# Crosswise high and low parts for the head selection, a feature-major router, and a new order in a one-core transformer block

**Trace summary.** How to read it: one execution, slowest core, us unless ns; L and a number is a source line. 1 busy time by engine, 2 the same in 40 slices (tenths; PEclk the granted TensorE clock), 3 DMA queues, 4 the chain that set the end, 5 groups by cost and what they waited for, 6 DMA issues and landing times.

```text
span 203.8 us, 4397 instructions
## 1 busy us (share of the span) xinstructions
PE 187.6 (92%) x1590; PEld 139.9 (69%) x1590; DVE 147.7 (72%) x376; ACT 137.8 (68%) x296; POOL 112.5 (55%) x125
## 2 busy tenths in 40 slices
PE   7899999999999999679999899999887989798994
PEld 7688666897647698556767667676665666573993
DVE  5764736258417498997989998799977898957515
ACT  4362399620766906668978779988775878599631
POOL 1222398534203432874589867598775797976010
PEclk9996999999999999999999999999999999999999
DMA  5991000000000261402154421455121652100002
GB/s 171 373 407 74 2 0 2 3 0 0 0 0 16 61 150 34 103 6 52 31 127 108 103 52 42 98 123 108 47 59 23 130 119 52 43 0 3 2 0 103
DMA packets 7413, 14.39 MB, mean 71 GB/s; under 512 B 1504, under 2 KB 2016, under 8 KB 7392
## 3 DMA queue, kind: packets, MB, share of 16 engines
q1 hardware_dynamic: 7392, 14.12, 26.1%
HBM read 5.20 MB, written 0.52 MB: 28 GB/s over the span
## 4 chain that ended last, share of the span: by engine, by line
PE 58%; DVE 20%; issue 7%; POOL 5%; ACT 4%; DMA 3%; SPq 2%; ACTq 0%; POOLq 0%; DVEq 0%
PE banks L580 5%; DVE guard L999 4%; PE banks L511 4%; PE banks L512 4%; PE banks L674 4%; PE banks L425 4%; PE banks L771 4%; DVE hat L865 3%; PE banks L691 3%; DMA diag<-slots 3%; PE banks L635 3%; PE banks L694 3%; PE banks L643 2%; POOL rstd L1234 2%; PE banks L645 2%
## 5 line engine op out<-in xcount | busy, mean ns | idle before, releaser
L1277 POOL TENSOR_TENSOR arena<-arena 128x512 f16<-128x512 f32 x64 | 73.7, 1173 | 28.0 <-ACT arena L1172 28.0
L1169 ACT ACTIVATE arena<-banks 128x512 f32<-128x512 f32 x64 | 39.6, 619 | 9.0 <-PE banks L694 9.0
L999 DVE TENSOR_REDUCE guard<-banks 128x4 f32<-128x512 f32 x64 | 40.1, 682 | 5.8 <-PE banks L674 5.4
L1172 ACT ACTIVATE arena<-banks 128x512 f16<-128x512 f32 x64 | 40.0, 625 | 0.0
L691 PE MATMUL banks<-diag,slots 128*128 128x512 f32 x64 | 30.6, 478 | 2.8 <-DVE guard_t L1009 2.4
L694 PE MATMUL banks<-guard_t,head_sel 128*128 128x128 bf16 x256 | 25.4, 222 | 0.0
L694 PEld LDWEIGHTS banks<-guard_t,head_sel 128*128 128x128 bf16 x256 | 14.5, 98 | 11.6 <-issue 9.8
L674 PE MATMUL banks<-diag,slots 128*128 128x512 f32 x64 | 20.4, 425 | 2.2 <-DMA diag<-slots 1.0
L1107 ACT ACTIVATE arena<-banks,abias 128x128 f32<-128x128 f32 x56 | 15.7, 404 | 8.8 <-PE banks L512 8.8
L1232 POOL TENSOR_SCALAR var_eps<-moments 128x4 f32<-128x4 f32 (+1 forms) x11 | 2.5, 229 | 28.5 <-DVE moments L854 25.4
L1158 ACT CAST slots<-banks 128x512 fp32r<-128x512 f32 x24 | 13.2, 605 | 5.8 <-PE banks L645 5.8
(11 more groups left out here) (167 smaller groups left out, 402.3 us busy)
## 6 DMA issues: line engine op xcount, KB each, us to landing
diag<-slots SPq DMA_DIRECT2D x48, 128.0 KB, 2.4
diag<-slots SPq DMA_DIRECT2D x32, 64.0 KB, 2.0
hidden_sb<-in_hidden_w_dram SPq DMA_DIRECT2D x1, 768.0 KB, 8.8
layer_sb<-in_layer_dram SPq DMA_DIRECT2D x1, 768.0 KB, 10.5
late_sb<-in_late_dram SPq DMA_DIRECT2D x1, 640.0 KB, 10.7
hidden_sb<-in_hidden_w_dram SPq DMA_DIRECT2D x1, 580.5 KB, 6.6
res<-in_x_dram SPq DMA_DIRECT2D x2, 256.0 KB, 4.2
arena<-in_ctx_turned_dram SPq DMA_DIRECT2D x1, 512.0 KB, 5.2
```

The lines of the kernel that those rows point to most:

```text
L999: dve.tensor_reduce(guard[:, i % 2, c * HC:(c + 1) * HC], by_batch(bank(("scores", i, c))), AX_X, ALU.max, negate=True).then_inc(S["scores ...
L1169: act.activation(pf[:, n % PR, :], bank(("probs1", i, c)), ACT.Exp, scale=SCALE1)
L1172: act.activation(ph[:, i % 2, c, :], bank(("probs1", i, c)), ACT.Exp, scale=SCALE1)\
L1277: pool.tensor_tensor(pl[:, i % 2, c, :], pf[:, n % PR, :], ph[:, i % 2, c, :], ALU.subtract)\
```

**Timings so far.**

| | before |
|---|---|
| median of 3 runs | 204.79 us (203.68 to 205.26) |
| the profiled execution's own time | 205.56 us |
| its span in the trace | 203.8 us |
| PE busy | 187.6 us (92%) |
| DVE busy | 147.7 us (72%) |
| ACT busy | 137.8 us (68%) |
| POOL busy | 112.5 us (55%) |

**Task.**

```python
# layer 0
nx = _layer_norm(x); weights = softmax((nx @ Wq) @ (ctx @ Wk).T * H**-0.5)
evidence = weights @ (ctx @ Wv)
combined = concat([nx, evidence, anchor])            # 3 * 128 features
router_probs = softmax(combined @ router_W + router_b)          # 3 experts
h = silu(einsum('btc,ecr->bter', combined, e_w1) + e_b1)        # 256 wide, each expert
routed = sum((h @ e_w2 + e_b2) * router_probs, experts)
g = sigmoid(silu(combined @ gate_w1 + gate_b1) @ gate_w2 + gate_b2)
x = x + g * (routed @ out_w + out_b)
# layer 1: self-attention, cross-attention with ctx, MLP
q, k, v = split(modulate(_ln(x)) @ W_qkv + b_qkv)               # 16 heads of 8
x = x + gate_a * (softmax(q @ k.T * 8**-0.5) @ v @ W_proj + b_proj)
x = x + (cross-attention of _ln(x) with _ln(ctx)) @ W_cproj + b_cproj
x = x + gate_m * (gelu(modulate(_ln(x)) @ W_mlp1 + b_mlp1) @ W_mlp2 + b_mlp2)
```

**Change tried.**

- Selection: of a head group, one half of the partitions now holds the high part and the other half the low part (`high_low`, crosswise), so that one product with 128 rows replaces two. ScalarE and VectorE make these halves with two instructions of 64 partitions for each projection instead of one of 128 each.
- Router: its logits are made with the 3 weight columns stationary and 512 tokens moving, get their bias on VectorE, and are turned back by four transposes for each half. The anchor's part of it is one product instead of nine.
- The constants of VectorE are written by a step of their own, behind the norms of layer 0.
- The gate's tanh and the gated sum stay in PSUM; the bank is held until `delta` has read it.
- The transfer of the turned context is split in two halves.
- The lists START, ITEM, SIDE_WORK and END are ordered anew throughout.

```diff
-    ("stats", 0), ("v0_out", 0), ("warm", 6), ("kq_w",), ("kq_w_out",), ("norm", 0), ("stats", 1), ("hat_out", 0),
+    ("stats", 0), ("v0_out", 0), ("hat_out", 0), ("warm", 6), ("kq_w_out",), ("kq_w",), ("warm", 4), ("v0", 0),
...
+    ("hidden", 1, 0), ("norm", 4), ("hidden_out", 1, 1), ("router_p", 1), ("consts",), ("values_out", 0),
...
-    (2, 6): [("proj", 2), ("proj", 3), ("values", 3), ("sel", 2, 0), ("sel_out", 2, 0), ("sel", 2, 1),
-        ("proj_out", 3), ("sel", 2, 2)],
...
+    (2, 4): [("proj_out", 2, 0), ("proj_out", 2, 1), ("proj_out", 3, 0), ("sel_out", 2, 0), ("proj_out", 3, 1)],
+    (2, 6): [("proj", 2)],
+    (2, 7): [("proj", 3), ("sel_out", 2, 1), ("sel_out", 2, 2), ("sel_out", 2, 3), ("values", 3)],
...
-        slot_sel = sb("slot_sel", [P, 4, NC, HC, 4, D], F32R)
+        slot_sel = sb("slot_sel", [P, 2, NC, HC, 4, D], F32R)
...
-        high = sb("high", [P, 2, HN], F32R)
-        low = sb("low", [P, 2, HN], F32R)
+        high_low = sb("high_low", [P, 2, 2, HN], F32R)
...
+        logit_t = arena0[:, 5120:5632]
...
-                at = o[:, (MH + 1) * NB:(MH + 1 + E) * NB].rearrange("p (b e) -> p b e", e=E)
-                pe.matmul(at, col("router_b").to_broadcast([P, P]), ident[:, 0:E].unsqueeze(1)
-                          .to_broadcast([P, NB, E]), start=True, stop=False)
-                for b in range(NB):
-                    last = pe.matmul(at[:, b, :], cols_of("cond")[:, b:b + 1].to_broadcast([P, P]), rw[:, 2, :],
-                                     start=False, stop=(b == NB - 1))
-                last.then_inc(S["anchor_made"], 1)
+                pe.matmul(o[0:E, (MH + 1) * NB:(MH + 2) * NB], rw[:, 2, :], c, start=True, stop=True)\
+                    .then_inc(S["anchor_made"], 1)
...
+            def router_(g):
+                combined_ready(g)
+                o = claim(("router", g), "router_ready", g + 1, ALL)
+                pair(o[0:E, :], lambda k: rw[:, k, :], g).then_inc(S["router_made"], 1)
+
             def probs_(g):
-
-                combined_ready(g)
+                after(S["router_ready"], g + 1)
                 o = claim(("probs", g), "probs_centered", g + 1, ALL)
                 for j in range(HB):
-                    at = o[:, j * E:(j + 1) * E]
-                    pe.matmul(at, tok(x_hat_t, g * HB + j), rw[:, 0, :], start=True, stop=False)
-                    last = pe.matmul(at, tok(ev_t, g * HB + j), rw[:, 1, :], start=False, stop=True)
+                    last = pe.transpose(o[:, j * E:(j + 1) * E], logit_t[0:E, j * P:(j + 1) * P], ident[0:E, 0:E])
                 last.then_inc(S["probs_t_made"], 1)
...
-                o = claim(("gate2", g), "gate_tanh", g + 1, ALL)
+                o = claim(("gate2", g), "res_ready", res_turn["delta", g], ALL)
...
-                k = 2 if HEADS[n][0][0] == "k" else 0
+                k = int(HEADS[n][0][0] == "k")
                 after(S["vec_const"], 1)
-                after(S["low_ready"], n + 1)
+                after(S["low_ready"], 2 * n + 1 + c // 2)
                 reader = ("slots_rest", 3 * n + c) if c else ("slots_first", n + 1)
                 o = claim(("sel", n, c), *reader, ALL)
-                pe.matmul(o, slot_sel[:, k, c].rearrange("p j s d -> p (j s d)"), high[:, n % 2, :],
-                          start=True, stop=False)
-                pe.matmul(o, slot_sel[:, k + 1, c].rearrange("p j s d -> p (j s d)"), low[:, n % 2, :],
-                          start=False, stop=True).then_inc(S["sel_made"], 1)
+                pe.matmul(o, slot_sel[:, k, c].rearrange("p j s d -> p (j s d)"), high_low[:, n % 2, c // 2, :],
+                          start=True, stop=True).then_inc(S["sel_made"], 1)
...
-            link(dve.memset(slot_sel[:].rearrange("p a c j s d -> p (a c j s d)").bitcast(F32), 0.0))
-            dve.memset(guard[:], 0.0)
-            dve.memset(guard_t[:], 0.0)
-            dve.memset(vals[:, :, :, :, 3 * D:VW].rearrange("p a b h o -> p (a b h o)"), 1.0)
-            dve.wait_ge(S["ident_made"], 1)
-            src = ident[:, :].rearrange("p (c j d) -> p c j d", c=NC, j=HC)
-            for a, slots in enumerate(((0, 2), (1, 3), (0, 1), (2, 3))):
-                for s in slots:
-                    last = dve.tensor_copy(slot_sel[:, a, :, :, s, :], src)
-            last.then_inc(S["vec_const"], 1)
+            def consts_(_):
+
+                link(dve.memset(slot_sel[:].rearrange("p a c j s d -> p (a c j s d)").bitcast(F32), 0.0))
+                dve.memset(guard[:], 0.0)
+                dve.memset(guard_t[:], 0.0)
+                dve.memset(vals[:, :, :, :, 3 * D:VW].rearrange("p a b h o -> p (a b h o)"), 1.0)
+                dve.wait_ge(S["ident_made"], 1)
+                for r in range(2):
+                    src = ident[rows_of[r], r * 2 * HC * D:(r + 1) * 2 * HC * D].rearrange("p (c j d) -> p c j d", c=2, j=HC)
+                    for t in range(2):
+                        for k, slots in enumerate(((0, 2), (0, 1)) if r == t else ((1, 3), (2, 3))):
+                            for s in slots:
+                                last = dve.tensor_copy(slot_sel[rows_of[r], k, 2 * t:2 * t + 2, :, s, :], src)
+                last.then_inc(S["vec_const"], 1)
...
-                dve.tensor_copy(rbias[:], o[:, (MH + 1) * NB:(MH + 1 + E) * NB].rearrange("p (b e) -> p b e", e=E))
+                dve.tensor_scalar(rbias[:], o[0:E, (MH + 1) * NB:(MH + 2) * NB], col("router_b")[0:E], None, ALU.add)
...
+            def router_(g):
+                dve.wait_ge(S["router_made"], g + 1)
+                if g == 0:
+                    dve.wait_ge(S["abias_ready"], 1)
+                if g:
+                    dve.wait_ge(S["probs_t_made"], g)
+                dve.tensor_tensor(by_batch(logit_t[0:E, :]), by_batch(bank(("router", g))[0:E, :]),
+                                  rbias[:, g * HB:(g + 1) * HB].unsqueeze(2).to_broadcast([E, HB, P]), ALU.add)\
+                    .then_inc(S["router_ready"], 1)
...
-                link(dve.tensor_tensor(small3[:, 2], o, rbias[:, g * HB:(g + 1) * HB], ALU.add))
-                link(dve.tensor_reduce(smalls[:, 0, :], small3[:, 2], AX_X, ALU.max))
-                dve.tensor_tensor(small3[:, 0], small3[:, 2], smalls[:, 0, :].unsqueeze(2).to_broadcast([P, HB, E]),
+                link(dve.tensor_reduce(smalls[:, 0, :], o, AX_X, ALU.max))
+                dve.tensor_tensor(small3[:, 0], o, smalls[:, 0, :].unsqueeze(2).to_broadcast([P, HB, E]),
...
-                link(dve.scalar_tensor_tensor(out=d, in0=by_batch(gate[g]), scalar=1.0, in1=d,
-                                              op0=ALU.add, op1=ALU.mult))
-                dve.tensor_tensor(t, t, d, ALU.add).then_inc(S["res_ready"], 1)
+                o = by_batch(bank(("gate2", g)))
+                link(dve.scalar_tensor_tensor(out=o, in0=o, scalar=1.0, in1=d, op0=ALU.add, op1=ALU.mult))
+                dve.tensor_tensor(t, t, o, ALU.add).then_inc(S["res_ready"], 1)
...
-            def proj_(n):
-                dve.wait_ge(S["high_ready"], n + 1)
-                dve.scalar_tensor_tensor(out=low[:, n % 2, :], in0=bank(("proj", n)), scalar=head_bias(n),
-                                         in1=high[:, n % 2, :].bitcast(F32), op0=ALU.add, op1=ALU.subtract)\
-                    .then_inc(S["low_ready"], 1)
+            def proj_(n, t):
+
+                at = rows_of[t]
+                dve.wait_ge(S["high_ready"], 2 * n + t + 1)
+                dve.scalar_tensor_tensor(out=high_low[rows_of[1 - t], n % 2, t, :], in0=bank(("proj", n))[at, :],
+                                         scalar=head_bias(n)[at, :], in1=high_low[at, n % 2, t, :].bitcast(F32),
+                                         op0=ALU.add, op1=ALU.subtract).then_inc(S["low_ready"], 1)
...
-                act.activation(gate[g], bank(("gate2", g)), ACT.Tanh, scale=0.5).then_inc(S["gate_tanh"], 1)
+                act.activation(bank(("gate2", g)), bank(("gate2", g)), ACT.Tanh, scale=0.5).then_inc(S["gate_tanh"], 1)
...
-            def proj_(n):
+            def proj_(n, t):
+
+                at = rows_of[t]
                 act.wait_ge(S["proj_made"], n + 1)
                 if n >= 2:
                     act.wait_ge(S["sel_made"], NC * (n - 1))
-                act.activation(high[:, n % 2, :], bank(("proj", n)), ACT.Identity, bias=head_bias(n))\
-                    .then_inc(S["high_ready"], 1)
+                act.activation(high_low[at, n % 2, t, :], bank(("proj", n))[at, :], ACT.Identity,
+                               bias=head_bias(n)[at, :]).then_inc(S["high_ready"], 1)
...
-                    (ctx_t, ctx_turned, "ctx_turned_in"), (res[:, HB:NB, :], x[1], "x_in1"),
+                    (half(ctx_t, 0), ctx_turned[:, 0:HN], "ctx_turned_in0"),
+                    (half(ctx_t, 1), ctx_turned[:, HN:], "ctx_turned_in1"), (res[:, HB:NB, :], x[1], "x_in1"),
```

(122 more changed lines are left out.)

98 lines of the change are left out of this document (22 added, 76 removed), and 16 rows, old and new, of the table END.

**Estimate beforehand.** TensorE was taken to bound the kernel up to about 75 us, TensorE and VectorE both nearly full in the attention items; 204.8 - 6.0 (first part) + 0.5 (items) gave 199.3 us, range 195.0 to 203.5 us.

**Effect.** Slower: a run takes 1.2% more time than it did.

The changed kernel took 207.31 us (median of 4 executions, 206.60 to 211.78) against 204.62 us for the kernel before: 1.0124 of its time, with an interval of 1.0066 to 1.0181. The span of the profiled execution grew from 203.8 to 205.7 us.

The account below looks back on a forecast made before the run.

Parts of the forecast that it names:

- The start: First part, before the attention items: constants 1.5, anchor 1.9, clock 0.7, projections 2.3 us gained, router 0.4 lost; 6.0 us gained.
- the 1.5 us counted for it: Ahead of the first norm: constants moved away, 1.5 us of earlier start, the transfer of x bounding the rest.
- Another term: Granted clock of 0.83 in 10 to 20 us, where the anchor's small products run: 0.7 us back.
- The step that failed: Attention items: 7.0 us of TensorE goes, VectorE gets 4.0 us; likeliest 0.5 us lost, between 2 gained and 3 lost.
- The rival named in the prediction: VectorE's 4.0 us whole in the items, clock dip moved, some 5 us of waits: 208 us; slower by over 1%: 0.08.

Follow-up runs that it names:

- a variant without this dip: The changed kernel with 10, 8 and 12 idle products on TensorE in three waits for a norm; 204.78 us, 0.9963 of the time before.

**Why the prediction was wrong.**

The forecast was 199.3 us, 5.3 us faster; the changed kernel took 207.3 us, 2.7 us slower.

**The main cause** is the crosswise selection. With it alone put back, all else of the change kept, the attention items took 97.2 us instead of 103.9, the clock held at 1.000, and the kernel took 202.4 us. Two of its effects are seen: ScalarE and VectorE get 16 instructions for every 8, and at full clock the kernels with these extra instructions took 2 to 3 us longer than those without; and TensorE's clock fell three times in the items, for 3.4, 3.4 and 6.8 us, each time during a wait for a norm or within 1.5 us behind it. How the loss divides between the two stays open. One profiled execution of each kernel gives a first reading: without the extra instructions, but with single products and three dips, the items were 3.6 us longer than with the selection put back, and with the extra instructions another 3.1 us longer, one of the dips then being 6.8 instead of 3.4 us.

**The start, forecast as 6.0 us gained, gave 4.6 us** up to the first attention result: the constants behind the norms, the anchor's small products gone, eight selection passes less. Moving the constants was worth more than the 1.5 us counted for it: the first norm began at 3.44 instead of 5.52 us, when x had landed. Another term missed: 0.7 us was to come back from the clock's dip between 10 and 20 us, but that dip stayed, at 0.83 of full speed over these 10 us before and after. It came behind the anchor's products (12.5 to 14.3 us), with TensorE counted busy for 9.93 of the 10 us; in an execution of a variant without this dip the first result came another 2.1 us sooner.

**The step that failed is the attention items.** It said that 7.0 us of TensorE passes go, that six instructions of 0.66 us come to VectorE, and that the difference is lost in waits, at 0.5 us of loss, with 3 us as the worst. The loss was 6.5 us. It took the passes for time that could be set against VectorE's, and it left out what their absence does to the clock.

First, in the items the runs show no time given back by the passes, and the clock fell without them. TensorE already stood still for 1.2 to 3.0 of every 25 us between 75 and 175 us of the kernel before, waiting for other engines, and a pass taken away ahead of such a wait doesn't end it sooner. Where the passes were few, the clock fell: 0.958 to 0.983 in the changed kernel, 0.966 to 0.983 with single products on parts made by one instruction each. Where they were all there, it held at 1.000 (selection put back) or at 0.982 to 1.000 (every product issued twice); the kernel before, with the new order of instructions, had 0.975 to 0.992, but in its profiled execution the dips came ahead of the first attention result. Idle products, whose results nobody reads, in three waits for a norm brought it to 0.998 or 1.000 and the time to 204.8 us. At half the clock the same work of TensorE behind the last of these norms took 6.3 us instead of 3.8.

What that adds to the kernel isn't fixed. Filling the waits took nothing from the changed kernel when it ran at 203.7 to 205.9 us and some 3 us when it ran at 206.6 to 207.5 us; from the kernel with single products on parts made by one instruction it took about 1 us. But the idle products themselves outlasted the waits, by about 1.6 and 3 us in these two runs, and hide some of the price. Nor is the changed kernel's time fixed by its mean clock: at 0.967 one execution took 205.9 us and another 211.8 us. The Trainium skill, in "TensorE: Matmul & The Clock Gate", section "HAM oscillation — how this bites in real kernels", tells of matmuls that start cold at half the clock because TensorE idled in a wait before them. The trace agrees: 1.33 of 4 us busy at a wait for a norm, then 5 us at 0.50, though no single wait was longer than 2.2 us.

Second, the extra instructions. The forecast had them, and its assumption that halving the partitions doesn't shorten an instruction was right: 750 ns on 64 partitions, 746 ns on 128. What failed is that the passes would pay for them. The Trainium skill, in "VectorE: DVE Perf Modes", section "Why `tensor_reduce` can't reduce along partition axis", describes each partition as a lane of its own, through which the free dimension streams. The trace agrees with 750 against 746 ns, and so it is with ScalarE at 683 against 710 ns. At a clock of 0.998 or more, two pairs of runs price them. With every selection product issued twice the kernel took 205.1 and 205.5 us; with pairs of products on parts made by one instruction each, 200.2 to 202.9 us. With the waits filled, it took 203.5 to 205.1 us with the extra instructions and 202.7 to 203.7 us without them. By their middles that is 2.8 and 2.0 us, each across two chips on which the kernel before took 203.8 to 204.5 us at a clock of 1.000. With few passes and unfilled waits the changed kernel took 203.7 to 205.9 us at 0.967 to 0.983, and 203.2 to 204.3 us without the extra instructions at 0.966 to 0.983. The runs don't fix it closer.

A third difference lies in the waits themselves. Each norm ends in four VectorE instructions (`hat`). They took 1.12 us where no product of GpSimd ran over them, and 1.96 to 2.86 us where one or two did. In the kernel before, one of the two norms of cross-attention met such products (2.00 us), in the changed kernel both did (1.96 and 2.85 us), and with the selection put back neither. The two items around these norms hold 5.1 of the 6.7 us by which the changed kernel's items exceed those with the selection put back, and the clock's two later dips lie in the same two items. No run moved a norm alone, so how much of this is the norm isn't shown.

**The rival named in the prediction**, 208 us, had VectorE's extra work come in whole, the clock's dip move into the denser work behind it, and the new order add some 5 us of waits. It came near the measured time largely by luck. VectorE's extra work did cost time. The clock's dip did not move into the denser work behind it; it stayed, and three more came in the attention items. And the new order did not add 5 us of waits: with the new order alone the kernel before took 1.0034 of its time (0.9954 to 1.0113).

**How firm the outcome is.** In the first comparison the change made the kernel slower, 1.0124 (1.0066 to 1.0181), at a clock of 0.958 and 0.959. In a second one three of its executions took 0.9933 (0.9832 to 1.0034), at 0.967 to 0.983. Neither is the forecast gain of 2.6%. Shown is that the selection put back gains in time and clock, that the kernels with the extra instructions took 2 to 3 us longer at full clock, and that the changed kernel's dips were gone with the waits filled. What the dips cost the kernel, and what the norms do, stays open.

**What to carry to other kernels.**

Before counting passes taken from TensorE as time, see where they lie: in a stretch where TensorE already waited for another engine's chain they gained nothing here, and with them gone the clock fell behind the waits. A few idle products in a wait show whether that is the cost, as long as they end before the wait does; check in the trace when the waiting instruction starts. An instruction split by partitions on VectorE or ScalarE was two full instructions here, so a form that halves TensorE's work by splitting them moves work onto engines that may be fuller. Put back one part of a change at a time: here the change without one of its parts was faster by 1.6% than the kernel before.

**What the runs showed of the hardware that was not expected.**

One fall of the clock has a price that the kernel before shows by itself: on one chip, six executions at a granted clock of 1.000 took 203.8 to 204.5 us and eight at 0.992 took 205.9 to 206.6 us, about 2 us more. In the profiled execution, at 0.992, the clock fell once, at 16.7 us for 3.4 us, where TensorE is always busy (10.00 of 10 us). Whether the dip comes differs between executions of one program.

VectorE's instruction of a norm (`hat`, 128x128 in fp32) took 0.33 to 0.35 us when GpSimd was idle, and 1.18 to 1.24 us in the attention items when GpSimd's products (128x512, about 1.2 us each) ran beside it for nearly all of that time. So a norm's four instructions took 1.12 us or up to 2.86 us, by where they fell among GpSimd's products, and TensorE waited for the last of them.
